# Cross-attention and a quantised FFN: float32 v and k, scores in 32-row groups without spills, row sums by TensorE and a power on GpSimd

## The diff under test

Context, Wk and Wv stay float32 and are multiplied so, without splits; context and Wv come in quarters, the last quarter of v is multiplied after the first scores. Half of q is computed for both batches at once (256 columns). K and q stay where they are: the scores use the 32 rows of a kv head as a 32-row tile of TensorE, four tiles in four banks in turn, the first scores from the high parts alone. The maxima are scattered into a zeroed buffer, transposed by a product with the identity, copied by ScalarE and added by a product of ones. The exponential with sums is gone: a float32 product with 32 columns of ones puts each sum on the 32 output rows of its head, ScalarE copies the bank, and GpSimd raises it to the power -1. A chain i = 2b + t holds four banks until its sums are copied. The orders on all engines are new; loads of codes and rows wait for other things than before.

```diff
@@ loads @@
-            load_ctx(0) ... load_piece(0) ... spill_k() ... fill_k() ... spill_q(b, t) ... fill_q(b, t) ... fill_max(b, t)
+            load_ctx(0)
+            load_wv(0)
+            load_ctx(1)
+            load_wv(1)
+            load_x(0)
+            load_ctx(2)
+            load_wv(2)
+            load_x(1)
+            load_ctx(3)
+            load_wv(3)
+            load_wk(0)
+            load_wk(1)
+            load_piece(0)
...
@@ TensorE @@
+            def v(i):
+                pe.wait_ge(ctx_loaded[i], 16)
+                pe.wait_ge(wv_loaded[i], 16)
+                for kc in (2 * i, 2 * i + 1):
+                    for b in range(B):
+                        ins = nc.tensor.matmul(bank_o[:, b * KVD:(b + 1) * KVD], ctx_v[:, kc, b, :], wv_v[:, kc, :],
...
+            def s(i):
+                b, t = divmod(i, NT)
+                pe.wait_ge(k_hi, 1)
+                pe.wait_ge(q_hi, (2, 3, 2, 4)[i])
...
+                    pe.wait_ge(exp_done, NG * i)
+                    pe.wait_ge(sum_out, i)
                 for j in range(REP):
+                    for g in GROUPS:
+                        rows = slice(HD * g, HD * g + HD)
+                        ins = nc.tensor.matmul(bank_r[g][:, j * P:(j + 1) * P], q_v["hi"][rows, b, t, j, :], k_v["hi"][rows, t, b, :],
+                                               start=True, stop=True, tile_position=(HD * g, 0))
+                ins.then_inc(s_full, 1)
...
+            def st(i):
...
+                for n, (a, m) in enumerate((*PARTS, (None, None))):
+                    for g in GROUPS:
+                        rows = slice(HD * g, HD * g + HD)
+                        if a is None:
+                            ins = nc.tensor.matmul(bank_r[g][:, :], ones16[rows, :], chain(max_t, i)[rows, :],
+                                                   start=False, stop=True, tile_position=(HD * g, 0))
+                            ins.then_inc(st_full, 1)
+                        else:
+                            nc.tensor.matmul(bank_r[g][:, :], k_v[a][rows, t, b, :],
+                                             q_v[m][rows, b, t, :, :].rearrange("p j n -> p (j n)"),
+                                             start=(n == 0), stop=False, tile_position=(HD * g, 0))
+
+            def sums(i):
+                pe.wait_ge(exp_done, NG * (i + 1))
+                for g in range(NG):
+                    ins = nc.tensor.matmul(bank_r[0][HD * g:HD * g + HD, :], ones32[:, :], prob(i, g),
+                                           start=True, stop=True, tile_position=(0, HD * g))
+                ins.then_inc(sum_full, 1)
...
+            s(0)
+            q_one(0, 0)
+            q_one(0, 1)
+            mt(0)
+            st(0)
+            q_one(0, 2)
+            q_one(0, 3)
+            sums(0)
+            s(1)
+            v(3)
+            q_one(1, 0)
+            mt(1)
+            st(1)
+            q_one(1, 1)
+            pv(0)
+            sums(1)
+            s(2)
+            q_one(1, 2)
+            q_one(1, 3)
+            mt(2)
+            pv(1)
+            st(2)
+            wo_(0, 0, 0)
+            wo_(0, 0, 1)
+            sums(2)
+            pv(2)
+            s(3)
...
+            sums(3)
             wo_(0, 1, 3)
+            pv(3)
             wo_(1, 0, 0)
...
@@ ScalarE @@
-            def exp_sum(b, u):
...
+            def sum_copy(i):
+                act.wait_ge(sum_full, i + 1)
+                if i >= 2:
+                    act.wait_ge(norm_done, i - 1)
+                nc.scalar.copy(rb_sb[:, i % 2, :], bank_r[0][:, :]).then_inc(sum_out, 1)
...
@@ VectorE @@
+            def max_(i, n):
...
+                nc.vector.tensor_reduce(neg_max[:, first:first + 3 * (P + 1) + 1:P + 1],
...
+            def norm(i):
+                dve.wait_ge(pv_full, i + 1)
+                dve.wait_ge(rb_ready, i + 1)
...
@@ GpSimd @@
+            def recip(i):
+                pool.wait_ge(sum_out, i + 1)
+                nc.gpsimd.tensor_tensor(rb_sb[:, i % 2, :], rb_sb[:, i % 2, :], minus_one[:, :].broadcast_to([P, REP * P]),
+                                        ALU.pow).then_inc(rb_ready, 1)
...
+            recip(0)
+            load_codes(1, 0)
             load_codes(0, 0)
+            load_codes(2, 0)
+            load_codes(1, 1)
+            recip(1)
+            recip(2)
+            recip(3)
+            rstd2_(0)
...
+            add(0, 0)
+            add(0, 1)
             add(1, 0)
```

More of the change, by code:

```diff
@@ L145, in build, with chain, o_raw, o_t @@
         wd_v = wd_sb[:, :].rearrange("p (k n) -> p k n", k=FC)
-        ctx_raw = probs[:, 0:KC * B * P]
-        ctx_flat = {h: probs[:, (2 + i) * 1024:(3 + i) * 1024].bitcast(F16) for i, h in enumerate(("hi", "lo"))}
-        ctx_v = {h: ctx_flat[h].rearrange("p (k b n) -> p k b n", k=KC, b=B) for h in ctx_flat}
         x_t_v = {h: x_t[h][:, :].rearrange("p (k b n) -> p k b n", k=KC, b=B) for h in x_t}
[L150 to L169, removed]
+        q_v = {h: q_sb[h][:, :].rearrange("p (b t j n) -> p b t j n", b=B, t=NT, j=REP) for h in q_sb}
+        k_v = {h: k_sb[h][:, :].rearrange("p (t b n) -> p t b n", t=NT, b=B) for h in k_sb}
+        def chain(buf, i):
+            return buf[:, i * REP * P:(i + 1) * REP * P]
+        def o_raw(i):
+            return xn[:, i * HALF:(i + 1) * HALF]
+        def o_t(h, i):
+            return x_t[h][:, i * HALF:(i + 1) * HALF]
+        def prob(i, g):
+            return probs[:, ((i % 2) * NG + g) * HALF:((i % 2) * NG + g + 1) * HALF]
+        inv_sb = [ctx_sb[:, 0:D], ctx_sb[:, D:2 * D]]
+        sgu_sb = [wv_sb[:, 0:FF], wv_sb[:, FF:2 * FF]]
+        sd_sb = wv_sb[:, D:2 * D]
+        invi_sb = wk_sb[:, 0:FF]
+        wq_f32 = [wq_sb[h][:, :].bitcast(F32) for h in ("lo", "hi")]
         def quarter(b, i):
-            return wq_lo32[:, i * D:(i + 1) * D] if b == 0 else slots[i][:, :]
+            return wq_f32[b][:, i * D:(i + 1) * D]
         def xs(b, u):
@@ L203, in q_ti, with ps, q_bank, xt_bank @@
             return eighth(b, 3)[:, FF // 2:FF].bitcast(F16)
[L205 to L220, removed]
+        def ps(name):
+            return stack.enter_context(nc.psum_tensor(name, [P, HALF], F32))
+        bank_r = [ps(f"bank_r{i}") for i in range(NG)]
+        bank_w = [ps(f"bank_w{i}") for i in range(2)]
+        bank_m, bank_o = ps("bank_m"), ps("bank_o")
+        def q_bank(n):
+            return bank_w[n % 2]
+        def xt_bank(b, half):
+            return bank_r[2 * b + half]
+        def f_bank(*at):
+            return bank_r[F_USES.index(at) % NG]
+        def gu_bank(b, u):
+            return (bank_m, bank_o)[u] if b == 0 else bank_w[u]
+        consts_ready, ones_ready = sem("consts_ready"), sem("ones_ready")
+        x_loaded, ctx_loaded, wv_loaded, wk_loaded = sems("x_loaded"), sems("ctx_loaded", 4), sems("wv_loaded", 4), sems("wk_loaded")
+        slot_loaded, codes_loaded, rows_loaded = sems("slot_loaded", SLOTS), sems("codes_loaded", 3), sem("rows_loaded")
+        v_full, k_full, v_ready, k_hi, k_lo = sem("v_full"), sem("k_full"), sem("v_ready"), sem("k_hi"), sem("k_lo")
         w_hi, w_lo = sem("w_hi"), sem("w_lo")
@@ L406, in _, with fill @@
         def _(pe):
-            def kv_waits(half, n):
-                pe.wait_ge(ctx_hi, half + 1)
-                pe.wait_ge(ctx_lo[half], 1)
-                pe.wait_ge(w_lo, n + 1)
-            def v(b, half):
-                kv_waits(half, (W_V0, W_V1)[half])
-                for kc in range(half * KC // 2, (half + 1) * KC // 2):
+            def fill(n):
+                for _ in range(n):
+                    nc.tensor.matmul(bank_w[0][:, 0:P], ident16[:, :], ident16[:, :], start=True, stop=True)
@@ new lines, in v @@
+            def v(i):
[4 more added lines that the diff above has]
+                        ins = nc.tensor.matmul(bank_o[:, b * KVD:(b + 1) * KVD], ctx_v[:, kc, b, :], wv_v[:, kc, :],
+                                               start=(kc == 0 and b == 0), stop=(kc == KC - 1 and b == B - 1))
+                if i == 3:
+                    ins.then_inc(v_full, 1)
@@ new lines, in k @@
+            def k(half):
+                pe.wait_ge(wk_loaded[half], 16)
+                for kc in range(half * KC // 2, (half + 1) * KC // 2):
+                    for t in range(NT):
+                        ins = nc.tensor.matmul(bank_m[:, t * B * P:(t + 1) * B * P], wk_v[:, kc, t, :],
+                                               ctx_v[:, kc, :, :].rearrange("p b n -> p (b n)"),
+                                               start=(kc == 0 and t == 0), stop=(kc == KC - 1 and t == NT - 1))
+                if half:
+                    ins.then_inc(k_full, 1)
@@ new lines, in xt, with q_both @@
+            def xt(b, half):
+                pe.wait_ge(xn_ready[b], 1)
+                for i in range(KC // 2):
+                    c = b * KC + half * KC // 2 + i
```

(301 more changed lines are left out.)

591 lines of the change are left out of this document (134 added, 457 removed), and 10 rows, old and new, of tables (S_USES, W_USES).

## The program it belongs to

```python
# x, ctx: (16, 128, 1024) f32; 32 heads of 32, 8 kv heads (4 query heads share one)
def xattn(query, ctx, Wq, Wk, Wv, Wo):
    q = (query @ Wq) -> (b, 32, 128, 32); k, v = (ctx @ Wk), (ctx @ Wv) -> (b, 8, 128, 32), each repeated 4 times
    probs = softmax(q @ k.T * 32 ** -0.5)
    return (probs @ v) -> (b, 128, 1024) @ Wo
def ffn(x, ...):                      # codes are integers held as floats
    qg, sg = dynamic_quant(bf16(x), inv_gate); qu, su = dynamic_quant(bf16(x), inv_up)
    inter = bf16(clip(silu(qg @ w_gate.T * sg * s_wgate) * (qu @ w_up.T * su * s_wup), -10, 10))
    qi, si = dynamic_quant(inter, inv_inter)
    return qi @ w_down.T * si * s_wdown
x = x + xattn(layernorm(x), ctx, ctx, Wq, Wk, Wv, Wo)
x = x + ffn(layernorm(x), ...)
```

## The kernel as it stood

| | |
|---|---|
| median of 3 runs | 139.43 us |
| profiled execution, span of the slowest of 8 cores | 135.7 us (cores 127.5 to 135.7) |
| busy: TensorE, VectorE, ScalarE, GpSimd | 102.3, 85.3, 74.3, 24.5 us |
| granted TensorE clock of that core, mean | 0.893 |
| TensorE busy and clock, 53 to 60 us | 5.38 of 7 us, 1.00 |
| the same, 60 to 70 us | 6.08 of 10 us, 0.61 |
| the same, 70 to 80 us | 8.22 of 10 us, 0.50 |
| ScalarE busy, 60 to 70 us | 9.40 us |
| chain that ended last | DMA 31%, VectorE 24%, issue 17%, GpSimd 7%, ScalarE 7%, TensorE 7% |
| of it, transfers | context 11%, max_rows to q_stack 7%, Wq 6%, q to memory 4%, q back 3% |
| bytes moved by the core's DMA | 22.57 MB |

### Its profile

One profiled execution on the slowest core, in us unless ns is written; L12 is line 12 of the kernel. 1 busy time (PEld: TensorE's weight loads), 2 busy tenths in 40 slices (PEclk: granted clock), 3 DMA queues, 4 the chain that ended last, 5 costly groups with the idle time before them and its releaser, 6 DMA issues.

```text
span 135.7 us, 2292 instructions; the slowest of 8 cores (127.5 to 135.7 us)
## 1 busy us (share of the span) xinstructions
PE 102.3 (75%) x862; PEld 64.6 (48%) x862; DVE 85.3 (63%) x136; ACT 74.3 (55%) x207; POOL 24.5 (18%) x26
## 2 busy tenths in 40 slices
PE   4902996999597296967585999997799968856750
PEld 4901685899496295862230134342334435433320
DVE  0006737998587190761557263987737869999992
ACT  3034136982875099798997749944421543952010
POOL 7450400400000000000000009000493029100020
PEclk9996589999999999996555558999999999999997
DMA  2999999979999958681286580999279006300044
GB/s 45 169 209 281 149 229 407 361 205 271 324 333 192 243 190 191 257 240 57 53 253 245 127 298 0 129 155 195 71 123 178 8 0 86 69 0 5 0 155 155
DMA packets 8778, 22.57 MB, mean 166 GB/s; under 512 B 1088, under 2 KB 3008, under 8 KB 8768
## 3 DMA queue, kind: packets, MB, share of 16 engines
q1 hardware_dynamic: 7904, 19.29, 49.6%
q0 software_dynamic: 864, 3.15, 13.9%
HBM read 23.20 MB, written 2.36 MB: 188 GB/s over the span
## 4 chain that ended last, share of the span: by engine, by line
DMA 31%; DVE 24%; issue 17%; POOL 7%; ACT 7%; PE 7%; SPq 4%; POOLq 0%; DVEq 0%
DMA probs<-in_ctx_t 11%; DMA q_stack<-max_rows 7%; DMA slot<-in_wq 6%; ACT bank_s L725 4%; DMA q_dram<-q_st 4%; DVE wq_lo L882 3%; DMA q_stack<-q_dram 3%; POOL wq_lo L1190 3%; DVE amax L994 3%; SPq L319 3%; PE bank_s L506 2%; DVE x_t_lo L905 2%; PE bank_w L571 1%; PE bank_w L515 1%; POOL w_up_codes L1180 1%
## 5 line engine op out<-in xcount | busy, mean ns | idle before, releaser
L725 ACT ACTIVATE bank_s<-bank_s,neg_max 128x128 f32<-128x128 f32 x64 | 21.9, 356 | 5.2 <-DVE neg_max L926 5.0
L453 PE MATMUL bank_w<-x_t_hi,wq_hi 128*128 128x128 f16 x128 | 21.9, 219 | 1.6 <-DVE wq_lo L882 1.5
L453 PE MATMUL bank_w<-x_t_hi,wq_lo 128*128 128x128 f16 x128 | 21.9, 219 | 0.0
L453 PE MATMUL bank_w<-x_t_lo,wq_hi 128*128 128x128 f16 x128 | 21.9, 219 | 0.0
L926 DVE TENSOR_REDUCE neg_max<-bank_s 128x4 f16<-128x512 f32 x16 | 10.8, 688 | 16.5 <-PE bank_s L469 16.5
L725 ACT ACTIVATION_READ_ACCUMULATOR bank_s<-bank_s,neg_max 128x1 f32 x64 | 14.3, 224 | 0.0
L453 PEld LDWEIGHTS bank_w<-x_t_hi,wq_hi 128*128 128x128 f16 x128 | 12.5, 98 | 2.0 <-DVE wq_lo L882 2.0
L417 PE MATMUL bank_s<-wv_hi,probs 128*128 128x256 f16 x32 | 7.9, 342 | 6.8 <-DVE wv_lo L882 5.7
L527 PE MATMUL bank_w<-wo_hi,x_t_hi 128*128 128x512 f16 x32 | 12.7, 396 | 0.0
L527 PE MATMUL bank_w<-wo_lo,x_t_hi 128*128 128x512 f16 x32 | 12.6, 395 | 0.0
L527 PE MATMUL bank_w<-wo_hi,x_t_lo 128*128 128x512 f16 x32 | 12.6, 393 | 0.0
(11 more groups left out here) (136 smaller groups left out, 208.0 us busy)
## 6 DMA issues: line engine op xcount, KB each, us to landing
slot<-in_wq SPq DMA_DIRECT2D x8, 512.0 KB, 8.5
slot<-in_wo SPq DMA_DIRECT2D x8, 512.0 KB, 6.4
q_stack<-q_dram SPq DMA_DIRECT2D x12, 128.0 KB, 3.3
probs<-in_ctx_t SPq DMA_DIRECT2D x2, 512.0 KB, 10.7
slot<-in_wv SPq DMA_DIRECT2D x2, 512.0 KB, 11.2
x_res<-in_x SPq DMA_DIRECT2D x2, 512.0 KB, 12.7
slot<-in_wk SPq DMA_DIRECT2D x2, 512.0 KB, 13.5
q_dram<-q_st SPq DMA_DIRECT2D x4, 256.0 KB, 5.0
```

Of the source, the lines that this page charges most:

```text
L453: ins = nc.tensor.matmul(work_bank("q", b, t)[:, j * P:(j + 1) * P], wq_v[a][:, REP * t + j, kc, :], x_t_v[m][:, kc, b, :], start=(kc == 0 ...
L725: ins = nc.scalar.activation(bank[:, j * P:(j + 1) * P], bank[:, j * P:(j + 1) * P], ACT.Exp, bias=neg_max[:, b, c:c + 1], accum_out=den[: ...
```

## Measured

Change in run time: +216.6%.

The kernel takes 440.99 us (median of 4, 439.27 to 442.73) against 139.54 us before (median of 4, 139.32 to 141.66): 3.166 times the time, interval 3.142 to 3.189. The profiled execution took 439.27 us, its slowest core has a span of 437.4 us, the others 430.9 and more.

What follows compares the result with a forecast made beforehand. Bounds: loads and splits, then the softmax chain, then VectorE's quantisation. First scores near 41 us, four chains of 8 to 11 us, Wo ending near 97 instead of 109, and an almost unchanged tail gave 128 us, range 120 to 137.

Steps and rivals of the forecast that it cites:

- the price of the power: GpSimd's inversion of the sums: left open, taken to hide behind the softmax chains up to about 10 us each.
- that rival: Slower case: power at some 30 ns a column, four 15 us inversions in a row, kernel 147 us; chance of slower 0.20.
- First scores near 41 us: Start of the softmax chains: projections from about 18 us, k, then half the queries in 10.6 us; 13 us earlier than before.
- k, which was to end near 29 us: K projection ahead of the queries: with projections starting at about 18 us, k was to end near 29 us.
- the forecast's 0.43 us each: Float32 products of context, Wk and Wv: 32 matmuls of 256 columns, four passes, 0.43 us each, 13.7 us in all.
- the three quarters that were said: Share of the 13.7 us of float32 products expected to run before the queries.
- Chains of 8 to 11 us: Four softmax chains following each other, each with scores, maxima, exponential, transposed maxima, second scores, sums and copy: 8 to 11 us.
- the 1 to 3.5 allowed: Second scores within each softmax chain: 1 to 3.5 us.
- Wo's end near 97 us: End of the Wo matmuls after the four chains, with stalls: near 97 us instead of 109.
- the 55 us of work that were forecast: TensorE during the chains: some 55 us of work, with queries 11, Wo 21 and the rest.
- The tail keeps its work.: After Wo, VectorE's quantisation work was to stay as before, apart from two adds moved to GpSimd.

## Afterwards

### Why the prediction was wrong

**The main cause.** Each of the four inversions raises 128x512 sums to the power -1 on GpSimd. That takes 159 ns a column, 81.9 us for each inversion; the four follow each other on that engine, and the outputs of each half of a batch wait for theirs. From the first power's start to the last one's end are 338.5 us. With only the operation changed to a product (1.04 us each, rows not normalised) the same stretch took 30.8 us and the kernel 134.25 us (one execution), and 134.25 + 307.7 = 442 us is the measured 441 us. With the power on half of the columns each took 41.15 us and the kernel 279.55 us, where the price by the column had given 278 to 288 us.

**The step that failed** was the price of the power. The prediction called it open, noted 1.42 us for a subtraction of 512 columns and 0.56 us for a power of one column, and put nothing for it into the sum of 128 us, because up to about 10 us each would hide behind the softmax chains. It took 81.9 us each, and nothing hides that. As its one way to be slower it named 30 ns a column, 147 us for the kernel. The mechanism of that rival (four inversions in a row on GpSimd, the Wo products behind them) is what happened; its price a column was short by five times. No row carried 10 us or 30 ns: one column at 0.56 us bounds a column only at 0.56 us, so by that row 512 columns could cost up to 287 us. A row of another operation says nothing of this one. A chance of 0.77 for faster was not to be had from it.

**First scores near 41 us.** They came at 43.9 us, 10.7 us earlier than before instead of 13: right in kind, 3 us short. The miss lies in k, which was to end near 29 us and ended at 32.7. Its 16 float32 products of 256 columns waited until 23.8 us for the transfer of Wk, for which the sum has no term, and took 8.86 us, where the forecast's 0.43 us each give 6.9: until 28 us the granted clock was 0.59. Ahead of the queries came 28 of the 32 float32 products, not the three quarters that were said. The 96 query products of 256 columns took 10.48 us (10.6 expected).

**Chains of 8 to 11 us.** With a multiplication in place of the power the four inversions began at 55.3, 65.0, 74.9 and 85.1 us, 9.9 us apart: the number is right. That the softmax chain sets this distance is not shown: from 70 us to the end of the Wo products at 97.2 us TensorE was busy all the time. The 32-row tiles run four at a time, so the second scores took 1.1 us, the low end of the 1 to 3.5 allowed.

**Wo's end near 97 us.** With the multiplication the last Wo matmul began at 96.81 us on the slowest core, against 108.66 before. The number is right, in part by luck: two misses cancel. The first scores of that execution came at 45.5 us, 4.5 us later than forecast, and the stretch from there to the end of Wo took 51.7 us instead of 56, with TensorE busy for 48.8 us instead of the 55 us of work that were forecast.

**"The tail keeps its work."** The work stayed and its length did not. The new order of the quantised FFN puts the down products of batch 0 ahead of the gate of batch 1, and VectorE waits for them while TensorE runs at half its clock (0.50 and 0.51 from 105 to 115 us). The last addition begins 30.0 us behind the second batch's rstd (the reciprocal root for the second layer norm), where it was 21.1 us before. With the multiplication and the old tail order it was 23.4 us, and the kernel took 126.9 us (median of all six executions 127.77). That this lies near the 128 us of the prediction's sum says little for the sum: that kernel leaves the inversion out and has the tail order of the kernel before. No run here has an inversion that is both right and cheap. The one try, VectorE's reciprocal of all 512 columns at 3.35 us each, took 145.46 to 149.44 us, all with some cores at a clock below 0.82; its cores at 0.92 and more spanned up to 137.6 us, as those of the kernel before did, so no gain shows.

### What to carry to other kernels

An operation whose price no row shows at its own size is not a term with an assumed value but a range with a bound, and when the path waits for it that range is the prediction's range: price it first, here by the slope between two widths. The same sum stood on 32 rows, so 65,536 powers were taken for 2,048 values a chain; at 0.40 us fixed and 159 ns a column a 128x16 layout would cost about 2.9 us (an estimate from these runs, not tried, without what it takes to spread the result over the rows again). The kernel before had the sums of a chain in that layout, and VectorE inverted them in 0.24 us:

```profile
L935 DVE RECIPROCAL rden<-den 128x16 f32<-128x16 f32 x4 | 1.0, 243 | 0.9 <-ACT bank_s L725 0.9
```

And a reordered tail deserves its own look at who waits for whom, even when its work is unchanged.

### What was not expected of the hardware

- Power on GpSimd: 159 ns a column of 128 values, linear from 1 to 256 to 512 columns (0.56 us with the exponent -0.5; 41.15 and 81.95 us with -1), 79 times a product with the same operands (1.04 us).
- VectorE's reciprocal: 1.745 us for 256 and 3.346 us for 512 float32 columns, 6.3 ns a column, where its product of the same shape takes 0.69 us. The Trainium skill, "VectorE: DVE Perf Modes", section "First, the fixed hardware budget", says that it runs as an iterative divide with a repeat count; the trace agrees that it is several times slower a column.
- Four 32-row matmuls of 512 columns in distinct row groups and banks follow the four before them at 0.22 us.
- TensorE's granted clock was 0.54 to 0.56 in the stretches between 70 and 360 us of the kernel after, in which it was busy about a tenth of the time, and 0.50 and 0.51 (1.2 GHz) from 105 to 115 us in the new tail, behind a wait of 2.90 us for ScalarE.
